# Layer norms and GAT projection a pair of tiles at a time inside round 1, and TensorE's adjacency product of a chunk ahead of its transposes

## What was changed

The whole-array norms and the separate chain for Wh are gone. In round 1, pair f's projected sums go through three VectorE pieces. `norm_1(f)` stands at the end of VectorE's period f + 2, `norm_2(f)` in period f + 3 behind `under` of the first tile, and `rectify(f)` behind `nearest` of that tile. The reciprocal roots are made by GpSimd: `scale(f, spread_1, scale_1)` at the end of its period f + 2, and `scale(f, spread_2, scale_2)` at the start of period f + 3. TensorE and ScalarE get the pieces `flip`, `wh` and `dst` among the small products. Round 1 has one more period. In round 0 the sum also takes in h through an identity product.

In the loop of TensorE, `rows_r` and one logits product stand ahead of `turns` and `products` of the same step; `recips` then waits for `products`.

```diff
 # VectorE, new pieces
+            def spread(src, done):
+                v.tensor_reduce(ln_m[:], src, AX.X, ALU.add)
+                v.drain()
+                v.tensor_scalar(ln_m[:], ln_m[:], 1.0 / D, None, ALU.mult)
+                v.drain()
+                v.tensor_tensor(zh_in, src, ln_m[:].unsqueeze(2).to_broadcast([P, 2, D]), ALU.subtract)
+                v.drain()
+                for j in range(2):
+                    v.scalar_tensor_tensor(cand[:, j, :], zh_in[:, j, :], 1.0, zh_in[:, j, :], ALU.mult, ALU.mult,
+                                           accum_out=ln_v[:, j:j + 1])
+                v.drain()
+                v.tensor_scalar(ln_v[:], ln_v[:], 1.0 / D, LN_EPS, ALU.mult, ALU.add).then_inc(done, 1)
+            def norm_1(f):
+                dve.wait_ge(tp_out, ring["out", NP + f, 0] + 1)
+                dve.wait_ge(zx_load, 32 * (f + 1))
...
+                v.tensor_tensor(zh_in, zh_in, z_out[:], ALU.add)
+                v.tensor_tensor(x_in, x_in, b_sb.unsqueeze(1).to_broadcast([P, 2, D]), ALU.add)
+                v.drain()
+                spread(zh_in, spread_1)
+            def norm_2(f):
+                dve.wait_ge(scale_1, f + 1)
+                for j in range(2):
+                    v.scalar_tensor_tensor(zh_in[:, j, :], zh_in[:, j, :], ln_r[:, j:j + 1], g_sb, ALU.mult, ALU.mult)
+                v.drain()
+                v.tensor_tensor(x_in, x_in, zh_in, ALU.add).then_inc(x2_ready, 1)
+                v.drain()
+                spread(x_in, spread_2)
+            def rectify(f):
+                dve.wait_ge(scale_2, f + 1)
...
 # VectorE, the loop of a round
                         under(here[0])
+                        if n and g >= 3:
+                            norm_2(g - 3)
                         if new:
                             take_in(there[0], 1)
                         nearest(here[0])
+                        if n and g >= 3:
+                            rectify(g - 3)
...
                     if g + 2 < NP:
                         squares(G + 2)
+                    if n and g >= 2:
+                        norm_1(g - 2)
 # GpSimd
+            def scale(f, ready, done):
+                pool.wait_ge(ready, f + 1)
+                pl.tensor_tensor(ln_r[:], ln_v[:], half_minus[:], ALU.pow)
+                ...
+                pl.tensor_tensor(ln_r[:], ln_r[:], ln_t[:], ALU.mult).then_inc(done, 1)
...
+                    if n and g >= 3:
+                        scale(g - 3, spread_2, scale_2)
...
                         second_parts(there[1])
                     if g >= 0 and g + 2 < NP:
                         moments(G + 2)
+                    if n and g >= 2:
+                        scale(g - 2, spread_1, scale_1)
 # TensorE, the loop
+                        if chunk(n, g, s):
+                            rows_r(n, *chunk(n, g, s))
+                        if g + 1 < NP and s == 1:
+                            logits(n, g + 1, 1, 1)
                         if chunk(n, g, s + 2):
                             turns(*chunk(n, g, s + 2))
                         if chunk(n, g, s):
                             products(n, *chunk(n, g, s))
-                        if g + 1 < NP and s == 1:
-                            logits(n, g + 1, 1, 1)
-                        if chunk(n, g, s):
-                            rows_r(n, *chunk(n, g, s))
                         event(n, g, s)
```

More of the change, by code:

```diff
@@ L88, in gnn_block @@
         u2_sb = sb("u2_sb", [D, STEPS, D])
-        gw_sb = sb("gw_sb", [D, D])
+        gw_sb = sb("gw_sb", [D, D + 2])
+        ends = sb("ends", [P, NT, 2])
+        ln_m = sb("ln_m", [P, 2])
+        ln_v = sb("ln_v", [P, 2])
+        ln_r = sb("ln_r", [P, 2])
+        ln_t = sb("ln_t", [P, 2])
+        half_minus = sb("half_minus", [P, 2])
         ga_sb = sb("ga_sb", [D, 2])
@@ L175, in gnn_block @@
         unread2 = k_t[:, 0:CH].bitcast(U8)
-        ga_wide = xn_t[:, 0:P]
+        wa_wide = xf_new[:, 0, :]
+        room = k_t[:, CH:2 * CH]
+        zh_in, x_in, h2_new = (room[:, 256 * k:256 * k + 256].rearrange("p (j d) -> p j d", d=D) for k in range(3))
+        g_sb, b_sb = room[:, 768:768 + D], room[:, 768 + D:768 + 2 * D]
         o_rec, o_x2, o_out = recip, xn, z_out
@@ L228, in gnn_block @@
         adj_used = sem("adj_used")
[L229 to L232, removed]
         s_gb = sem("s_gb")
-        s_x2 = sem("s_x2")
+        wa_wide_ready = sem("wa_wide_ready")
+        zx_load = sem("zx_load")
+        spread_1, spread_2 = sem("spread_1"), sem("spread_2")
+        scale_1, scale_2 = sem("scale_1"), sem("scale_2")
+        x2_ready = sem("x2_ready")
+        ln_done = sem("ln_done")
+        ends_store = sem("ends_store")
+        d_load = sem("d_load")
+        wh_store = sem("wh_store")
+        wh_load = sem("wh_load")
         x2_store = sem("x2_store")
-        s_h2 = sem("s_h2")
         an_load = [sem("an_load0"), sem("an_load1")]
@@ L290, in between @@
                 yield ("form", G + 2, 0)
-            if g >= 2 and s == 5:
+            if 2 <= g < NP + 2 and s == 5:
                 yield ("norm", G - 2, 0)
-            if g >= 2 and s == 7:
+            if 2 <= g < NP + 2 and s == 7:
                 yield ("out", G - 2, 0)
@@ L296, in between @@
                 yield ("q", G - 2, 0)
+            if g >= 3 and n == 1 and s == 2:
+                yield ("flip", G - 3, 0)
+            if g >= 3 and n == 1 and s == 4:
+                yield ("wh", G - 3, 0)
+            if g >= NP + 1 and n == 1 and s == 4:
+                yield ("dst", G - 3, 0)
         for n_ in range(STEPS):
@@ L300, in gnn_block @@
                 ring["form", NP * n_ + g_, 0] = len(ring)
-            for g_ in range(NP + 2):
+            for g_ in range(NP + 2 + n_):
                 for s_ in range(16):
@@ L344, in store_q, with load_zx, store_x2, store_wh @@
                 sp.dma_start(q_dram[1, G], q_out).then_inc(q_store, 16)
+            def load_zx(f):
+                if f == 0:
+                    sp.wait_ge(lg_full, 2 * NT)
+                    sp.wait_ge(z_store, 16 * NP)
+                else:
+                    sp.wait_ge(x2_store, 16 * f)
+                    sp.wait_ge(ln_done, f)
+                sp.dma_start(zh_in, z_dram[0, f]).then_inc(zx_load, 16)
+                sp.dma_start(x_in, x_v[:, 2 * f:2 * f + 2, :]).then_inc(zx_load, 16)
+            def store_x2(f):
+                sp.wait_ge(x2_ready, f + 1)
+                sp.dma_start(x2_dram[2 * f:2 * f + 2].rearrange("t p d -> p t d"), x_in).then_inc(x2_store, 16)
+            def store_wh(f):
+                sp.wait_ge(tp_out, ring["wh", NP + f, 0] + 1)
+                sp.dma_start(z_dram[0, f], h2_new).then_inc(wh_store, 16)
+                if f < NP - 2:
+                    sp.dma_start(q_dram[0, f, 0, :].rearrange("(j p) -> p j", p=P), ends[:, 2 * f:2 * f + 2, 1],
+                                 allow_slow_non_contiguous=True).then_inc(ends_store, 16)
             def store_xf(G):
@@ L367, in _ @@
                     has_a = 1 <= g <= NP
+                    if g >= 3 and n == 1:
+                        store_x2(g - 3)
+                        load_zx(g - 2)
                     if has_a:
@@ L375, in _ @@
                         load_adj(2 * G - 1, 1)
-                    if g >= 2:
+                    if g >= 2 and n == 0:
                         store_z(G - 2)
-                    if g >= 2 and n == 0:
                         store_q(G - 2)
+                    if n == 1 and g == NP + 1:
+                        sp.wait_ge(tp_full, ring["turn", tile_no(1, NP - 3, 0), 7] + 1)
+                        sp.wait_ge(ends_store, 16 * (NP - 2))
+                        sp.dma_start(d_1[:, 0:FAR].rearrange("p (g i) -> p g i", i=256),
+                                     q_dram[0, 0:NP - 2, 0, :].partition_broadcast(P)).then_inc(d_load, 16)
+                    if g >= 3 and n == 1:
+                        store_wh(g - 3)
                     if has_a and G < STEPS * NP:
@@ L392, in _ @@
                         load_q(1, g)
[L394 to L409, removed]
+                    load_zx(0)
+                    sp.dma_start(g_sb, ln_g.partition_broadcast(P)).then_inc(s_gb, 16)
+                    sp.dma_start(b_sb, ln_b.partition_broadcast(P)).then_inc(s_gb, 16)
             def load_edges(t):
                 sp.dma_start(adj_tile[t % 2], adj[P * t:P * t + P]).then_inc(an_load[t % 2], 16)
+            sp.wait_ge(tp_full, ring["turn", tile_no(1, NP - 2, 0), 7] + 1)
+            load_edges(1)
             sp.wait_ge(adj_used, 2 * 2 * NT)
             load_edges(0)
[L416 to L419, removed]
+            sp.wait_ge(at_used, 8 * 2 * NT)
+            sp.wait_ge(wh_store, 16 * (NP - 1))
+            for j in range(2):
+                sp.dma_start(xa_nat[:, j:NT - 2:2, 0:D], z_dram[0, 0:NP - 1, :, j, :].rearrange("g p d -> p g d")
+                             ).then_inc(wh_load, 16)
+            store_x2(NP - 1)
+            sp.wait_ge(x2_store, 16 * NP)
```

(119 more changed lines are left out.)

118 lines of the change are left out of this document (37 added, 81 removed).

## What the kernel has to compute

```python
def _L0_gnn_ref(X, S, W1, W2, W3, U1, U2, ln_g, ln_b):
    R = S + jnp.eye(N, dtype=X.dtype)
    R = R / R.sum(-1, keepdims=True)
    Z = jnp.zeros_like(X)
    Xf = X
    Xa = X
    for n in range(STEPS):                           # 2
        A = _top_p_attention(Xa, W1, W2, W3)         # N x N, softmax rows cut to 0.9 of their mass
        Xf = R @ Xf
        Xa = A @ Xa
        Z = Z + Xf @ U1[n].T + Xa @ U2[n].T
    h = X + Z
    ...                                              # layer norm of h, times ln_g, plus ln_b

def _L1_gnn_ref(x, adj, W, a):
    Wh = x @ W
    e_src = Wh @ a[:d_out]
    e_dst = Wh @ a[d_out:]
    e = jax.nn.leaky_relu(e_src[:, None] + e_dst[None, :], NEG_SLOPE)
    mask = (adj > 0) | jnp.eye(N, dtype=bool)
    e = jnp.where(mask, e, NEG_INF)
    return jax.nn.softmax(e, axis=1) @ Wh

h = jnp.maximum(_layernorm(x, axis=-1), 0.0)
x = x + _L0_gnn_ref(h, adj, ...)
h = jnp.maximum(_layernorm(x, axis=-1), 0.0)
x = x + _L1_gnn_ref(h, adj, L1_gnn_W, L1_gnn_a)
```

## Baseline

| what | value |
|---|---|
| median time | 2699.44 us |
| profiled execution: its own time | 2707.6 us |
| profiled execution: span | 2705.8 us |
| PE busy | 2050.1 us (76%) |
| DVE busy | 2088.5 us (77%) |
| ACT busy | 1864.6 us (69%) |
| POOL busy | 718.9 us (27%) |
| window 1130 to 2040 us (round 1), of 910 us | PE 683.75, DVE 747.80, ACT 730.81, POOL 319.39 |
| window 2180 to 2230 us (layer norms), of 50 us | PE 0.00, DVE 36.40, ACT 0.23 |
| window 2300 to 2640 us (GAT), of 340 us | PE 294.43, DVE 330.25, ACT 211.34 |

### One profiled run, no edit

The page is one execution under the profiler, slowest core; times in us unless marked ns, Lnnn a source line. Parts: engine busy times, 40 slices in busy tenths (PEclk is TensorE's granted clock), DMA queues, the critical chain, the costliest instruction groups (busy, mean ns, idle before and its releaser), DMA issues.

```text
span 2705.8 us, 43495 instructions
## 1 busy us (share of the span) xinstructions
PE 2050.1 (76%) x15432; PEld 1789.2 (66%) x15432; DVE 2088.5 (77%) x3633; ACT 1864.6 (69%) x2902; POOL 718.9 (27%) x1363
## 2 busy tenths in 40 slices
PE   3569999998769994487864884885888905699988
PEld 1258877887658882276743774774777903689888
DVE  3598888888898812987798878878877254999996
ACT  3687887888657735998855896887798302566665
POOL 0143333334223201332343324333332000111110
PEclk9789999999989996699877997998899957899999
DMA  3012222232212340022211221221222352545542
GB/s 89 35 36 90 94 93 87 86 96 82 85 53 85 101 135 21 3 83 67 67 49 51 70 80 51 67 80 55 67 65 81 98 159 64 190 174 194 190 174 75
DMA packets 68043, 238.32 MB, mean 88 GB/s; under 512 B 6864, under 2 KB 44240, under 8 KB 47312
## 3 DMA queue, kind: packets, MB, share of 16 engines
q1 hardware_dynamic: 66640, 234.22, 26.1%
q10 hardware_dynamic: 1152, 1.05, 0.2%
HBM read 220.69 MB, written 14.55 MB: 87 GB/s over the span
## 4 chain that ended last, share of the span: by engine, by line
PE 32%; ACT 21%; DVE 21%; issue 11%; DVEq 9%; ACTq 4%; DMA 1%; SPq 1%; POOL 0%; POOLq 0%
PE ps_lg L1319 5%; PE ps_tp L1358 5%; DVE e_ring L1238 5%; ACT unread L680 4%; PE ps_r L1383 4%; PE ps_r L1368 4%; DVEq L1248 4%; PE ps_a L1368 4%; ACT e_ring L647 4%; PE ps_a L1383 4%; ACT at_ring L752 2%; DVEq L1044 2%; ACTq L732 2%; DVE w_buf L1113 2%; DVE xf_nat L1229 2%
## 5 line engine op out<-in xcount | busy, mean ns | idle before, releaser
L752 ACT COPY at_ring<-ps_tp 128x512 f32<-128x512 f32 x512 | 288.3, 579 | 344.7 <-PE ps_tp L1358 340.7
L1319 PE MATMUL ps_lg<-k_t,q_cur 64*128 64x512 f32 x1024 | 289.8, 689 | 270.3 <-DVE e_ring L989 254.8
L680 ACT ACTIVATE unread<-e_ring,minus,rate 128x4096 uint8<-128x4096 f32 x108 | 410.8, 3804 | 4.8 <-issue 0.3
L1358 PE MATMUL ps_tp<-ident,e_ring 128*128 128x128 f32 x1728 | 281.4, 288 | 108.5 <-ACT at_ring L752 108.5
L1319 PEld LDWEIGHTS ps_lg<-k_t,q_cur 64*128 64x128 f32 x1024 | 98.1, 206 | 374.1 <-DVE e_ring L989 256.5
L1057 DVE MAX8 cand<-w_buf 128x8 f32<-128x256 f32 x1024 | 340.1, 415 | 0.1
L1050 DVE SCALAR_TENSOR_TENSOR w_buf<-e_ring,hi 128x4096 f32<-128x4096 f32 x54 | 242.2, 4485 | 121.9 <-ACT hi L743 114.6
L989 DVE TENSOR_SCALAR_CACHE_REDUCE e_ring<-ps_lg 128x2048 f32<-128x2048 f32 x108 | 247.5, 2292 | 110.0 <-PE ps_lg L1319 103.9
L1358 PEld LDWEIGHTS ps_tp<-ident,e_ring 128*128 128x128 f32 x1728 | 206.2, 147 | 180.9 <-ACT at_ring L752 142.4
L1151 DVE SCALAR_TENSOR_TENSOR e_ring<-e_ring,vst 128x4096 f32<-128x4096 f32 x54 | 240.3, 4483 | 69.5 <-issue 69.5
L499 POOL TENSOR_SCALAR tgt<-zrow 128x1 f32<-128x1 f32 x64 | 107.4, 1678 | 698.2 <-ACT e_ring L647 572.3
(11 more groups left out here) (322 smaller groups left out, 4814.8 us busy)
## 6 DMA issues: line engine op xcount, KB each, us to landing
adj_ring<-in_adjt SPq DMA_DIRECT2D x128, 1024.0 KB, 5.1
adj_ring<-in_adj SPq DMA_DIRECT2D x16, 2048.0 KB, 7.7
e_ring<-in_adj SPq DMA_DIRECT2D x16, 2048.0 KB, 7.9
q_cur<-q_scratch SPq DMA_DIRECT2D x64, 64.0 KB, 2.7
z_scratch<-z_out SPq DMA_DIRECT2D x32, 128.0 KB, 3.6
e_ring<-z_scratch SPq DMA_DIRECT2D x2, 2048.0 KB, 16.6
x_scratch<-h_nat SPq DMA_DIRECT2D x1, 2048.0 KB, 8.6
x_scratch<-e_ring SPq DMA_DIRECT2D x1, 2048.0 KB, 13.9
```

Of the source, the lines that this page charges most:

```text
L680: sc.activation(unread[:], exps_of(T), (ACT.Relu, ACT.Sign)[kind], bias=minus1[:], scale=rate[:, k:k + 1], accum_out=sums[:, k, kind:kind ...
L752: sc.copy(at_ring[:, i % 4, :], ps_tp[:, use % 2, :]).then_inc(tp_out, 1)
L1319: mm = t_.matmul(ps_lg[:, u, 512 * c:512 * c + 512], q_cur[rows, g % 2, P * j:P * j + P], k_t[rows, col:col + 512], start=True, stop=True)
L1358: mm = t_.transpose(bank[:, P * i:P * i + P], exps_of(T)[:, P * blk:P * blk + P], ident[:])
```

## On the chip

Slower: a run takes 2.2% more time than it did.

The changed kernel takes 2760.35 us (median of four runs, 2750.98 to 2763.19); the kernel before took 2700.36 us beside it. The ratio is 1.0217, 95% interval 1.0192 to 1.0242: slower by 2.2%. The profiled execution is the fastest of the four, 2750.98 us with a span of 2749.2 us at a mean granted clock of 0.894. The others had 0.886 to 0.890. It lies 9 us under its median and the profiled execution before (2707.6 us) 7 us over its own, so the two traces differ by 43 us where the medians differ by 60: 17 us of the growth lie in no trace.

What follows compares the result with a forecast made beforehand. The prediction took the round 1 loop closed by VectorE's wait for GpSimd's root, and the tail, to decide: 2699 - 112 (tail) + 130 (round 1) + 3 (round 0) = 2720 us, lowered to 2715 us, range 2640 to 2765 us.

Steps and rivals of the forecast that it cites:

- The tail: Behind round 1: only the last pair stays, about 30 us where 141 us were spent, so about 112 us come back.
- one wait in round 1: VectorE, ahead of norm_2, waits about 10.7 us for scale_1, which GpSimd makes behind second_parts and moments.
- the loop that the wait closes: Round 1: stalled logits product delays transposes, ScalarE's second search and the next scale_1; 11 us a period, 12 periods, 130 us.
- ScalarE's copies: Round 1: ScalarE's own new copies, about 1 us, counted within the 11 us of growth a period.
- the other side: Round 1: engines absorb the wait, a period grows only by about 3.5 us of VectorE work; 2640 us; faster by over 0.2%: 0.36.
- round 0: Round 0 pays about 3 us for identity products and setup.
- the same cyclic order: TensorE: putting rows_r ahead only shifts the order; the logits product ahead of the transposes is in the 11 us.
- a discount: Whole kernel: some of the stall should be absorbed, so 2715 us is forecast under the sum of 2720 us.

## Review

### Why the prediction was half right

The stretches below run between starts of VectorE's operation `under`, which comes once a tile, in the profiled executions.

**The tail.** Forecast: about 112 us come back, since only the last pair stays behind round 1, with 30 us of work where the kernel spent 141. The stretch from the last `under` to the first exponents went from 213.5 to 104.2 us, 109 us less. The size holds, in part by luck: the last pair needs 22 us from its reciprocals on, not 30, but the reciprocals come about 10 us later, behind a load that VectorE waits 15.92 us for and the forecast didn't have.

**The main cost: one wait in round 1.** Forecast: the first reciprocal root stands last in GpSimd's list of a period, VectorE comes for it at the start of the next one, waits about 10.7 us, and the loop through the logits products and ScalarE makes a period 11 us longer, 130 us in all. Measured: waits up to 11.1 us, 96.4 us in 12 waits and 87 us of it in eight, and 135 us more from tile 6 to tile 31 of round 1. With that root made ahead of the second tile's parts, and nothing else changed, the kernel took 2669.4 us instead of 2760.4 us, and the stretch 896.5 us instead of 979.9 us. This wait is the main cause of the measured outcome: without it the change would have been 1.2% faster, with it, it is 2.2% slower. The Trainium skill (PSUM — Partial Sum Buffer, section "Engine vs sequencer instructions") says that the queues of ScalarE, VectorE and GpSimd are strictly first in, first out. By that rule, the trace agrees: for one pair late in round 1, VectorE's sums for the root ended at 2215.6 us and VectorE got the root at 2235.1 us, some 20 us later, as the root was listed behind work that waits for ScalarE.

**The mechanism was right, its make-up was not, and that the sum fits is luck.** The forecast gave the 11 us a period to the loop that the wait closes, with ScalarE's copies for about 1 us of it, in all of 12 periods. The loop's share of the 135 us is 83 us (979.9 less 896.5). Only eight of the 12 pairs wait 10.8 to 11.1 us, and the early root makes them 7.7 to 11.4 us shorter. In the four that follow a pair with a further search on VectorE, for rows whose border is still open, the wait is at most 0.8 us and nothing is lost. The other 52 us stay when the wait is gone. In the four pairs with that search, the 6.4 us of new small operations on VectorE go with 5.6 us of growth each, and repeating 3 us of them cost 2.9 us more, so there it is VectorE's work. The eight other pairs grow by 3.7 us each, but repeating the 3 us cost them only 0.6 us, so what their growth is made of stays open. In size the 3.7 us are what the forecast named for the other side, 3.5 us a period if the engines absorbed the wait. They didn't absorb it in eight periods; both costs are in the kernel at once.

**The step that failed: round 0 and the order on TensorE.** The forecast took 3 us for round 0 and said that putting the adjacency product ahead only shifts the same cyclic order. Round 0 grew by 20 us: 4 us by its eleventh tile, and 16 us after that. With TensorE's old order back, and the late root kept, that last stretch took 567.4 us (568.2 before, 584.1 with the change) and the kernel 2731.6 us. In that stretch ScalarE waited 107.9 us for transposes before, 122.1 us with the change, and 108.5 us with the old order back. The order is cyclic only where nothing else is in the list. Behind three of a period's four logits products the transposes used to come first, and ScalarE is idle for them there (3.18 us at one such place). Now the adjacency product stands in between, and the fourth logits product stands ahead of the transposes of its step. With only that fourth product put back, the stretch took 581.0 us and the kernel 2743.8 us, so how the cost divides between the two is open. In round 1 the same order cost nothing: 980.9 us with the old one, 979.9 us with the new.

**The 45 us between forecast and median.** About 16 us are round 0's, over the 3 us forecast. 5 us are a discount: the forecast was 2715 us, under its own sum of 2720 us, as some of the stall should be absorbed, and round 1 as a whole didn't show it. 5 us are round 1's and 3 us the tail's, less 2 us in the GAT stage; 1 us is the kernel before, which took 2700.4 us beside the changed one and not 2699.4. The remaining 17 us are not in the two traces: the profiled execution was the slowest of its kernel before and the fastest after. The other executions after had a lower granted clock (0.886 to 0.890 against 0.894), which goes with their longer times; what lowers it is open.

**Direction and size.** The direction came out as forecast, as did the wait, its place and the loop, though in eight periods and not in 12. The size did not: 60 us measured, 15 us forecast. Two terms of opposite sign, each over 100 us, nearly cancel, and the 16 us missed in a side term are as much as the whole growth that was forecast.

### What to carry to other kernels

When work is folded into a pipeline of static lists, check for each value where its producer stands in its own engine's list, not when its inputs are ready. Five tiny operations, listed behind two blocks of which the first waits for another engine, cost 91 us here, and moving them up was the whole remedy. Look also whether the wait comes in every period: here a longer period ahead of it made it vanish. Before an independent product is put ahead of a dependent one, look whether a third engine sits idle for the dependent one at that place. When a forecast is the difference of two large terms, look at every side term as closely as at them.

### What the runs showed of the hardware

Over the whole span the mean granted TensorE clock of the profiled executions was 0.889 to 0.894 for the three kernels with the late root (the changed one, and those with TensorE's old order or only its logits product put back) and 0.902 to 0.903 for the three with the root made early; the kernel before, which has a long stretch without TensorE behind round 1, had 0.894. Between tile 6 and tile 31 of round 1 it is 0.88 before, 0.85 after and 0.88 with the early root. The windows view of that stretch, first after, then with the early root; the columns are the stretch and its length, busy us and instructions of PE, PEld, DVE, ACT and POOL, then granted clock, DMA share and GB/s:

```profile
1264.00:2244.00 980.00, 647.03 (x4658) 554.06 (x4658) 756.04 (x1693) 684.21 (x1157) 357.61 (x814) 0.85 0.19 62
```

```profile
1266.00:2163.00 897.00, 640.06 (x4623) 555.88 (x4624) 756.57 (x1693) 681.35 (x1155) 350.64 (x809) 0.88 0.21 67
```

VectorE's busy time is the same to half a us (756.0 and 756.6) over spans of 980 and 897 us, which says again that the 83 us were waiting and not work.

TensorE comes out of the wait at a lower clock. In the changed kernel the eight products of a logits group that start at 1933.40, behind 11.91 us of idle time, take 3.78 us. With the early root the same group starts at 1876.58 behind 1.17 us and takes 1.99 us. The windows view of the two, after first:

```profile
1933.40:1937.18 3.78, 3.78 (x9) 1.25 (x9) 3.78 (x12) 0.00 (x0) 0.00 (x0) 0.50 0.00 0
```

```profile
1876.58:1878.58 2.00, 2.00 (x9) 0.77 (x9) 2.00 (x7) 2.00 (x5) 1.24 (x6) 1.00 0.00 0
```

The granted clock is 0.50 in the first, the lower of the two levels (1.2 GHz), and 1.00 in the second (2.4 GHz). From tile 6 to tile 31 of round 1 such slow groups, of 3.4 us or more, come 11 times in the changed kernel, seven of them behind waits of 11.8 to 12.1 us. With the early root there are three, each behind 28 us or more. Such a group takes about 1.8 us longer, and as the transposes stand behind it, ScalarE waits for that as well.
